# Graph network on one core: layer 1's rows scattered into a second node table during its own rounds

**Profile.** How to read it: one execution, slowest core, us unless ns; L and a number is a source line. 1 busy time by engine, 2 the same in 40 slices (tenths; PEclk the granted TensorE clock), 3 DMA queues, 4 the chain that set the end, 5 groups by cost and what they waited for, 6 DMA issues and landing times.

```text
span 4338.7 us, 35848 instructions
## 1 busy us (share of the span) xinstructions
PE 2537.0 (58%) x7625; PEld 1144.3 (26%) x7625; DVE 2654.2 (61%) x4035; ACT 2232.9 (51%) x4035; POOL 2494.6 (57%) x2386
## 2 busy tenths in 40 slices
PE   0343442545442332221028888888888888699997
PEld 0222321211211111110013333333433333233332
DVE  6687775333326776554017777777777676587875
ACT  0245553222223332231018888888888887476765
POOL 7778887777766677775762222222222221677773
PEclk9966666555555555555559999999999999799998
DMA  5244543222221222222222222222222221554541
GB/s 73 70 146 173 177 165 114 66 61 65 61 52 47 53 52 47 44 47 50 50 56 73 68 68 70 73 70 63 69 70 72 73 70 41 143 157 142 154 147 59
DMA packets 360193, 363.48 MB, mean 84 GB/s; under 512 B 229255, under 2 KB 246368, under 8 KB 359902
## 3 DMA queue, kind: packets, MB, share of 16 engines
q1 hardware_dynamic: 265610, 289.02, 22.0%
q0 software_dynamic: 75584, 72.08, 8.0%
q10 hardware_dynamic: 18836, 0.60, 0.3%
HBM read 261.57 MB, written 107.16 MB: 85 GB/s over the span
## 4 chain that ended last, share of the span: by engine, by line
PE 36%; POOL 16%; issue 15%; DVE 13%; ACT 6%; DMA 2%; DVEq 1%; ACTq 0%; SPq 0%; POOLq 0%
PE ps L1868 24%; PE ps L2187 6%; POOL T L957 5%; DVE sc L1130 4%; POOL eca L948 4%; POOL idxo L948 3%; POOL gat L948 2%; PE ps L1886 2%; PE ps L1892 2%; DVE ksign L1118 2%; ACT ksign L2317 2%; POOL sc L948 1%; DVE sf L1118 1%; PE ps L2095 1%; ACT pk L2317 1%
## 5 line engine op out<-in xcount | busy, mean ns | idle before, releaser
L948 POOL DMA_INDIRECT gat<-T,idx x596 | 584.9, 981 | 1093.5 <-DVE idx L1127 872.3
L1892 PE MATMUL ps<-mats,ksign 64*128 64x64 f32 (+1 forms) x540 | 87.3, 308 | 723.5 <-DVE ksign L1118 723.5
L1868 PE MATMUL ps<-ksign,mats 128*128 128x512 f32 (+1 forms) x636 | 391.3, 725 | 142.4 <-DVE ksign L1127 99.3
L948 POOL DMA_INDIRECT sc<-in_x,idxo x288 | 332.5, 1155 | 98.4 <-issue 84.1
L1118 DVE TENSOR_TENSOR ksign<-ps,ksign 128x512 f32<-128x512 f32 (+1 forms) x208 | 141.4, 686 | 346.3 <-ACT ksign L2317 337.5
L1886 PE MATMUL ps<-mats,pk 128*128 128x128 f32 x536 | 96.2, 321 | 344.3 <-DVE pk L1118 238.4
L952 POOL DMA_INDIRECT d1x<-X,idx x196 | 237.8, 1213 | 73.2 <-issue 55.5
L2317 ACT ACTIVATE ksign<-ps 128x512 f32<-128x512 f32 (+1 forms) x276 | 163.5, 592 | 225.0 <-PE ps L1868 188.3
L957 POOL DMA_INDIRECT out<-ot,idx x196 | 207.9, 1061 | 123.6 <-issue 56.7
L1892 PEld LDWEIGHTS ps<-mats,ksign 64*128 64x128 f32 (+1 forms) x540 | 63.4, 185 | 810.2 <-issue 502.3
L948 POOL DMA_INDIRECT idxo<-in_dst,idx x196 | 223.5, 1141 | 59.7 <-issue 59.1
(11 more groups left out here) (464 smaller groups left out, 7345.2 us busy)
## 6 DMA issues: line engine op xcount, KB each, us to landing
mk<-MK SPq DMA_DIRECT2D x102, 256.0 KB, 3.4
T<-d1o SPq DMA_DIRECT2D x32, 805.7 KB
dn<-T SPq DMA_DIRECT2D x100, 257.8 KB
d1x<-in_x SPq DMA_DIRECT2D x32, 781.2 KB
out<-sc SPq DMA_DIRECT2D x100, 250.0 KB
M<-dn SPq DMA_DIRECT2D x51, 266.0 KB, 14.7
mk<-RW SPq DMA_DIRECT2D x50, 256.0 KB, 6.2
sc<-EAT SPq DMA_DIRECT2D x25, 512.0 KB
```

The lines of the kernel that those rows point to most:

```text
L948: pool.indirect_dma_start(out=dest, out_offset=None, in_=table, in_offset=bass.IndirectOffsetOnAxis(ap=index, axis=0)).then_inc(done, 16)
L1868: m = pe.matmul(dest, lhsT, rhs, start=(k == 0), stop=(k == len(parts) - 1))
L1892: m = pe.transpose(dest[:, rows * t:rows * (t + 1)], a[0:rows, blk[t]], ident[0:rows, 0:rows])
```

**Starting point.**

| what | before |
|---|---|
| median of 3 runs (lowest to highest) | 4340.89 us (4340.89 to 4343.13) |
| the profiled execution's own time, its span | 4340.49 us, 4338.7 us |
| busy: PE, DVE, ACT, POOL | 58%, 61%, 51%, 57% |
| layer 1's gathers on POOL (first start to last end) | 1279.6 to 1955.4 us |
| layer 1's scatters on POOL | 1958.2 to 2235.8 us |
| first dense tile's load issued | 2236.9 us |
| moved in the 40 slices | 41 to 177 GB/s |

**Task.**

```python
edge_index = jnp.stack([src, dst])
x = _layernorm(x + L0(x, edge_index, edge_attr_128, ...))
x = _layernorm(x + L1(x, edge_index, ...))
#   L1: row, col = edge_index; softmax over the edges of each row; out[row] += alpha * xp[col]
x = _layernorm(x + L2(x, W, b, src, dst))
x = _layernorm(x + L3(x, edge_attr_4, node_vec, ..., edge_index))
...
```

**Modification.** ScalarE copies `T` to a new table `T2` in HBM before its first round of layer 1, in 25 DMAs of 1.06 MB. Layer 1 still gathers from `T`; its new rows are scattered into `T2`, and what comes behind reads `T2`. From round 6 on (where GpSimd waits for the copy) four chunks a round are loaded back and scattered, never later than three rounds behind: 42 chunks by the end of round 16, and the last 7 behind it. The ids of round i + 9 are gathered in round i, from i = 0. The number of gathers and scatters is the same.

```diff
-KEPT_AT = ROUNDS - 3
+KEPT_FROM = 6
+COPIES = 25
...
+        def kept_chunks(i):
+
+            n = [0]
+            for j in range(ROUNDS):
+                most = 4 if j >= KEPT_FROM else 0
+                n.append(min(n[-1] + most, max(0, W * (j - 2))))
+            return EDGE_CHUNKS[n[i]:n[i + 1]] if i < ROUNDS else EDGE_CHUNKS[n[ROUNDS]:]
+
+        T2 = nc.dram_tensor("T2", (N, TW), F32, kind="Internal").ap()
+        s_copy = sem("s_copy")
+
+        def part_of(table, k):
+            return table[k * (N // COPIES):(k + 1) * (N // COPIES), :].rearrange("(p r) c -> p (r c)", p=16)
...
-            over_rounds(sp, l1, KEPT_AT)
+            for i in range(ROUNDS):
+                if i + 1 < ROUNDS:
+                    l1_in(i + 1)
+                for g in G:
+                    if i:
+                        sp.wait_ge(h1_sem[g], 16 * i)
+                l1_out(i)
+                if i + 2 < ROUNDS:
+                    for c in kept_chunks(i + 2):
+                        kept_rows_in(c)
             for g in G:
-                sp.wait_ge(h1_sem[g], 16 * KEPT_AT)
-            for c in EDGE_CHUNKS[:KB]:
-                kept_rows_in(c)
-            for i in range(KEPT_AT, ROUNDS - 1):
-                l1(i)
-            l1_out(ROUNDS - 1)
-            for c in EDGE_CHUNKS[KB:]:
-                if c == W * (ROUNDS - 1):
-                    for g in G:
-                        sp.wait_ge(h1_sem[g], 16 * ROUNDS)
+                sp.wait_ge(h1_sem[g], 16 * ROUNDS)
+            for c in kept_chunks(ROUNDS):
                 kept_rows_in(c)
...
-                    sp.dma_start(dn[0:DP, g, :, :], dense_rows(i, g, T)).then_inc(dn_sem[g], 16)
+                    sp.dma_start(dn[0:DP, g, :, :], dense_rows(i, g, T2)).then_inc(dn_sem[g], 16)
...
                     if i >= DFIRST:
-                        pool.wait_ge(dl_sem[g], 64 * (i + 1 - DFIRST))
+                        pool.wait_ge(dl_sem[g], 64 * len([j for j in range(DFIRST, ROUNDS) if real(j, g)]))
...
-                    scatter(T, idx[:, I_SRCH, 4 * c + t:4 * c + t + 1], kept[b][:, t, :], kept_out[b])
+                    scatter(T2, idx[:, I_SRCH, 4 * c + t:4 * c + t + 1], kept[b][:, t, :], kept_out[b])
 
             pool.wait_ge(s_dl_first, 64 * W * DFIRST)
             for i in range(ROUNDS):
                 gathers1(i)
-                if DFIRST <= i + 1 < ROUNDS:
-                    dst_rows(i + 1)
-            for g in G:
-                pool.wait_ge(L1.gat[g], 128 * rounds_of(g))
-            for c in EDGE_CHUNKS:
+                if i + DFIRST < ROUNDS:
+                    dst_rows(i + DFIRST)
+                if i == KEPT_FROM:
+                    pool.wait_ge(s_copy, 16 * COPIES)
+                for c in kept_chunks(i):
+                    kept_rows_out(c)
+            for c in kept_chunks(ROUNDS):
                 kept_rows_out(c)
...
-                        gather_all(gat[:, g, t, 0:TW], T, index(I_DSTC, c, t), l2_gat[g])
-                        gather_all(gat[:, g, t, TW:2 * TW], T, index(I_SRCD, c, t), l2_gat[g])
+                        gather_all(gat[:, g, t, 0:TW], T2, index(I_DSTC, c, t), l2_gat[g])
+                        gather_all(gat[:, g, t, TW:2 * TW], T2, index(I_SRCD, c, t), l2_gat[g])
...
+            for k in range(COPIES):
+                act.dma_start(part_of(T2, k), part_of(T, k)).then_inc(s_copy, 16)
             over_rounds(act, l1, ROUNDS - 1)
```

More of the change, by code:

```diff
@@ L783, in l1_out @@
                     sp.dma_start(rows_of(H1, i, g), ot[:, g, :, :]).then_inc(h1_sem[g], 16)
-            def l1(i):
-                l1_in(i + 1)
-                l1_out(i)
             l1_in(0)
```

**Estimate beforehand.** GpSimd's issuing was taken to bound the stage, so only POOL's waits could be won: first dense load at 2216 us against 2237, 21 us won, less 5 us for slower gathers, 16 us net: 4325 us, range 4303 to 4375.

**After the run.** New time over old: 0.9946, so faster.

| | before | after |
|---|---|---|
| median (lowest to highest) | 4342.91 us (4340.89 to 4346.53, 5 runs) | 4319.14 us (4316.37 to 4322.20, 5 runs) |
| span of the profiled execution | 4338.7 us | 4314.6 us |
| first dense tile's load issued | 2236.9 us | 2211.0 us |

The ratio of the times is 0.9946, 95% interval 0.9932 to 0.9961: the kernel got faster by about 24 us. The two spans differ by 24.1 us. The stage from layer 1's first gather to the first dense load took 2236.9 - 1279.6 = 957.3 us and now takes 2211.0 - 1277.5 = 933.5 us, so 23.8 us of it lie there; the 2 us before it and the 2 us behind it cancel.

What follows compares the result with a forecast made beforehand.

Steps and rivals of the forecast that it cites:

- The scatters look exposed, but their cost is POOL's own.: Scatter stretch, 282 us for 196 scatters with other engines nearly idle: the cost is POOL's issuing, and their number stays.
- The early waits: POOL's waits in layer 1's early rounds, about 44 us (30, 9 and some 5 at the start), can be won.
- A new wait of about 40 us behind the last gather: Behind round 15's last gather: 75 us of compute and stores remain, POOL has only some 36 us of work.
- The 25 us for the last reload: POOL's wait for the last reload before the scatters, 25 us, counted among the waits the change can win.
- POOL's rate up to round 15's last gather: 472 gathers at 1.32 us, 148 scatters at 1.33 us, plus 5 us: 823 us, ending near 2103 us.
- 5 us for the copy: Copy of 26.4 MB under rounds 0 to 5, some 280 us at 94 GB/s; 5 us allowed for slower gathers.
- The strongest way to the other side: First rounds: copy's long packets delay gathers, masks or ScalarE's queue some 60 us; time near 4385 us; slower: 0.28.

**Why the prediction was right, and where its terms were off.**

The forecast was 4325 us, 16 us faster; measured were 4319.14 us, 24 us faster. The main cause, as forecast: POOL's issuing of indirect DMAs bounds this stage, 676 of them before and after, and the change took away only waits between them. POOL's waits for other engines and DMAs fell from 67 to 42 us, and the stage from 957 to 933 us. The 220 us in which the other engines stood still looked like the prize and were not: with the in-round scatters left out the kernel took 4169 us, so inside the rounds they cost 150 us.

The 8 us between forecast and result are what is left of larger errors: the rounds took 14 us less than their sum, the copy 2 us more, the stretch behind round 15's last gather 5 us more, and the last scatters 1 us less. Point by point:

- **"The scatters look exposed, but their cost is POOL's own."** Right. POOL was busy 688 us of the stage before and 685 us after.
- **The early waits vanish.** Right for 40 of the 44 us, but it takes both parts of the change; the other 4.5 us, at the start, stayed. The ids moved alone gave a ratio of 1.0009: the waits reappeared in the rounds that the ids had left. The scatters and the copy alone gave 1.0052, slower: POOL then had nothing to issue in the first rounds and waited 48 us for ScalarE's packs, 38 of them behind the copy. Together, ids fill rounds 0 to 7 and scatters fill the rest.
- **A new wait of about 40 us behind the last gather.** Right in kind, 34.8 us measured. From the issue of round 15's last gather to the landing of the next reload pass 80.1 us, which POOL's remaining work, 45 us, does not fill. The forecast had 75 and 36 us. Its 75 us began at that gather's landing, 2.4 us after its issue, and its 36 us lacked four scatters that it had put into the rounds and charged 1.3 us where each instruction took 1.4. With three chunks reloaded earlier this wait fell to 18.5 us and the first dense load came 16 us earlier.
- **"The 25 us for the last reload."** The size is right, the name is not. In the kernel before, POOL waited for the reload of the seventh of 49 chunks, which stood in SyncE's queue behind round 16's store while its buffer had long been free. Issuing that reload before the store might have won most of the 25 us without a second table, about as much as the whole change did. That is an estimate from the trace; no run tested it.
- **POOL's rate up to round 15's last gather.** Mis-sized: 823 us forecast without the copy; 816.5 measured, of which 7.3 us are the copy's wait, so 809 us. Of these 14 us, 5 were for the wait at the start, which stands before the first gather and not in this stretch. 5 more were for four scatters: 144 of them come before that gather, not 148. Only the other 3 or 4 us are the rates: 1.32 us was charged to a gather and 1.33 to a scatter, and measured, with the gap of 0.30 us, were 1.29 and 1.39, so two errors of 8 to 12 us largely cancelled.
- **Why the scatters in the rounds made the gathers cheaper.** The shortest gather takes 0.94 us and a quiet scatter 0.97, and what POOL was busy above that was 494.7 - 480 x 0.94 = 43.5 us and 193.3 - 196 x 0.972 = 2.8 us before, and 475.9 - 480 x 0.94 = 24.7 us and 182.0 - 168 x 0.972 = 18.7 us after: 46 and 43 us. With the 168 in-round scatters left out it was 42 us, all of it on the gathers. The work of DVE (VectorE) in the stage is the same in all three (459, 458 and 457 us busy). So the excess did not grow with the number of POOL's instructions beside DVE; moving scatters in between only spread it. That it goes with DVE's work is argued from these sums: no run here varied DVE's work. The Trainium skill, "SBUF — State Buffer", section "SBUF: two separate sides", says that DVE, in some forms of its instructions, and GpSimd share a port pair which one instruction locks while the other fully blocks; the constant sum is consistent with it.
- **5 us for the copy.** 7.3 us measured as a wait of POOL, right in size, but by less margin than it looked; with the ids moved ahead and no copy there was no wait at this place. The copy did not spread over 280 us: it ran for 90 us, the DMA engines 97% busy at 315 GB/s in all, and round 0's last chunk came 29 us late. POOL's lead of a round of gathers and the early ids absorbed 22 of these. With a second copy behind the first the kernel took 4390 us, 68 us more. Beside the copy the eight gathers of a chunk, issued every 10 us, landed every 18 to 20 us; the copy moved 26.40 MB in 1200 packets, 22 KB each, and POOL's queue 2.25 MB in 2912 up to 1400 us. The Trainium skill, "DMA: Bandwidth & Descriptors", section "Queues, rings and completion order", says that each DMA engine takes turns between queues by whole packets; the slower landing fits that, though packet size was not varied.
- **The strongest way to the other side** (long packets or ScalarE's own queue hold up the first rounds). It did not come true, but is real: the doubled copy showed both, ScalarE held in its DMA issues until 1368 us, and gathers that landed late.

**What to carry to other kernels.**

When an engine issues all of a stage's indirect DMAs, price a reordering by that engine's waits, not by the idle time of the others: the work moved keeps its price, and the gain is at most the waits, less the new one at the end. Check that the stretch that work is moved out of does not become bound by another engine; here either half of the change alone gave nothing or a loss. A bulk copy beside gathers is cheap only as long as the issuing engine has other work ahead, and the copy's issues must not fill the queue of an engine that the gathers' data wait for. And where a wait is for a load, look first at what stands before that load in its queue.

**What the runs showed of the hardware.**

- A copy from HBM to HBM of 26.4 MB in 25 DMAs, each with 16 runs of 66 KB, took about 90 us, in which the DMA engines moved 315 GB/s with the gathers beside it; chunks of eight gathers then came 18 to 20 us apart instead of 10.
- Issuing such a DMA took ScalarE 0.57 to 1.08 us while 25 were issued, and 3.06 us in the median, up to 6.19, for 25 more behind them: with some 25 outstanding the issuing engine was held.
- POOL's slowdown beside DVE was a sum that stayed while the number of POOL's instructions beside DVE changed: 42 us with 480 of them, 46 with 504 and 43 with 648.
